# Layer 2's row stores issued from ScalarE's queue instead of SyncE's

## The chip, the cores and the metric

The kernel runs on one core of a Trainium2 chip. A core has five engines with an instruction stream each: TensorE (PE), VectorE (DVE), ScalarE (ACT), GpSimd (POOL) and SyncE (SP). They run on their own and meet at semaphores. Transfers between the chip's memory (HBM) and the core's (SBUF) are carried out by 16 DMA engines, but some engine must issue each transfer in its instruction stream; SyncE does little else. The metric is the device time of the whole program in microseconds (us), the median of several executions.

## The reference

A graph network of four layers over 12500 nodes and 200000 edges, sorted by destination. Each layer normalizes the node vectors, computes something per edge, reduces it over the edges of a node and adds the result to the nodes. The change is in layer 2, an attention layer:

```python
msg_src = node_input @ w_src + b_src
msg_dst = node_input @ w_dst
message = msg_src[edge_src] + msg_dst[edge_dst]
rad_w = _radial_mlp(edge_scalars, fc_w1, fc_b1, fc_w2, fc_b2, fc_w3, fc_b3)
message = message * edge_attr * rad_w
message = message @ w_sep + b_sep
msg_h = message.reshape(n_edges, H, AH + VH)
alpha = _smooth_leaky_relu(msg_h[:, :, :AH])
value = msg_h[:, :, AH:]
score = jnp.einsum('ehk,ahk->eh', alpha, alpha_dot)
att = _segment_softmax(score, edge_dst, n_nodes)[..., None]
out = jax.ops.segment_sum(value * att, edge_dst, num_segments=n_nodes)
```

## The kernel before

`layer2_edges` works through the 200704 (padded) edges in 392 groups of 512. One pass of the software pipeline, here called a slot, advances every stage by one group. `pipelined4` gets, for each engine, a list of (stage, lag): in slot m the engine runs each listed stage, in the order of the list, for group m minus its lag. So the list is the order of the engine's instructions, and nothing reorders it. The loop body holds eight slots (WIDE). The first 24 slots are written out ahead of the loop, 360 run in 45 iterations of it on SyncE (46 iterations on the others), and the rest (8 more, and 15 that drain the pipeline) are written out behind it.

A group goes this way. SyncE loads the edge attributes (L1539, two groups at a time), the places of destination rows in a window of the table and the edge weights (L1548, two groups at a time), and masks (L1563, four groups at a time). For windows it reads four row numbers out of SBUF into a register (L1570) and issues four loads of 128x128 (L1571). GpSimd gathers source rows (L1605). TensorE turns the attributes (L1784); ScalarE copies them out of PSUM (`attributes`, L1724); the radial MLP is a matmul, four activations on ScalarE (`mlp_activated`, L1730 to L1733) and a gating on VectorE (L1642). TensorE sums window and gathered rows (L1807, L1808), VectorE weights them (L1656, L1660). Then come the alphas (L1739, L1740 on ScalarE, L1667 on VectorE), the scores, the softmax' maxima and exponentials (L1748, L1754, every fourth slot), and the values, weighted on VectorE (L1709). TensorE's `join` (L1856) keeps the rows of each run of equal destinations that stand at its end, in the two PSUM tiles pJ and pK. ScalarE's `rows` (L1768 twice, L1769) copies them and the maxima to an SBUF tile `row` of 128x4x144 floats, 288 KB. SyncE's `store` (L1576) writes it to `edge_rows_2` in HBM.

There are two `row` buffers, so `rows` of a group waits for the store of the group two before (semaphores `st`). pK also holds the turned attributes, in its last quarter: TensorE turns new attributes only when the rows have been copied out, and joins only when the attribute copy is done.

The lags that matter: on SyncE `store` has lag 15 and stands first in the slot; on ScalarE `rows` has lag 14, and the order is narrow, weights, rows, mlp_activated, alphas, attributes, exponents. `rows` raises the semaphore `s_row`, and `store`, TensorE's `attributes` and its `join` wait for it.

Of the kernel before, what the change touches and what calls it, by code (L numbers as in the profile page):

```python
# [24 lines left out]
ds = bass.ds  # L25

P = 128
TPG = 4
G = TPG * P
# [7 lines left out]
WIDE = 8  # L37
# [36 lines left out]
def nth8(i, b, less=0):  # L74

    return i * WIDE + (b + 1 - less)
# [27 lines left out]
def pipelined4(eng, n, lags, deepest, peel_last=False, width=SLOTS):  # L104


    extra = (deepest + width - 1) // width
    end = n - 1 if peel_last else n
    for i in range(min(end, extra + 1)):
        stages(i, n, lags, width)  # L110
    if end > extra + 1:
        with eng.Fori(extra + 1, end) as i:
            stages(i, n, lags, width)
    for i in range(end, n + extra):
        stages(i, n, lags, width)
# [1343 lines left out]
def layer2_edges(k, a, plain, out_rows):  # L1459
# [4 lines left out]
    nc, n = k.nc, k.EP // (WIDE * G)  # L1464
# [7 lines left out]
    ldw, gs, st = ([k.sem(f"e2_{x}{b}") for b in range(4)] for x in ("windows", "gathered", "stored"))  # L1472
    DEEPEST = 15
# [6 lines left out]
    with ExitStack() as c, nc.Block() as block:  # L1480
# [13 lines left out]
        top, high, p = many(2, "top", [P, P]), many(2, "high", [P, P]), many(2, "p", [P, P])  # L1494
        ends, pvx, row = many(2, "ends", [P, TPG, P]), many(2, "pvx", [P, TPG, P + H]), many(2, "row", [P, TPG, W2COLS])
        x12, t12, mea, xa, ta = (one(x, [P, G]) for x in "x12 t12 mea xa ta".split())
        d, pm = one("d", [P, P]), many(2, "pm", [P, 2 * P])
# [16 lines left out]
        @block.sync  # L1514
        def _(sp):
            sep = a["L2_gnn_w_sep"].rearrange("c (h t v) -> t c h v", h=H, t=2)
            loads = [(w1[32 * j:32 * j + 32, j % 2, (lo, hi)[j // 2]], a["L2_gnn_fc_w1"]) for j in range(TPG)]
            for half in (lo, hi):
                loads += [(w2[half, half], a["L2_gnn_fc_w2"]), (w3[half, :], a["L2_gnn_fc_w3"]),
                          (b1[half], a["L2_gnn_fc_b1"].unsqueeze(1)), (b2[half], a["L2_gnn_fc_b2"].unsqueeze(1))]  # L1520
            loads += [
                      (wa[:].rearrange("p (h v) -> p h v", h=H), sep[0]), (wv[:].rearrange("p (h v) -> p h v", h=H), sep[1]),
                      (b3, a["L2_gnn_fc_b3"].unsqueeze(1)), (adot, a["L2_gnn_alpha_dot"].rearrange("o h v -> (h v) o"))]
            loads += [(ba[HV * h:HV * h + HV], a["L2_gnn_b_sep"][2 * HV * h:2 * HV * h + HV].unsqueeze(1)) for h in range(H)]
            sp.wait_ge(s_wch, 4)
            for to, of in loads:
                sp.dma_start(to, of).then_inc(s_ld, 16)
            sp.wait_ge(s_ld, 16 * len(loads))
            sp.sem_inc(s_made, 1)

            def attr_pair(i, b):
                if b % 2:
                    return
                padded = isinstance(i, int) and i == n - 1 and b >= 4
                e = slice((b - 4) * G, (b - 2) * G) if padded else ds(i * (WIDE * G) + b * G, 2 * G)
                if after8(i, b, 4):
                    sp.wait_ge(s_At, nth8(i, b + 1, 4))
                    k.settle(sp)
                sp.dma_start(attr[(b // 2) % 2][:], (k.EATT if padded else a["edge_attr_32"])[e, :].rearrange("(j p) f -> p j f", p=P)  # L1539
                             ).then_inc(lda[(b // 2) % 2], 16)  # L1540

            def line_pair(i, b, tile, table, used, loaded):
                if b % 2:
                    return
                if after8(i, b, 4):
                    sp.wait_ge(used, nth8(i, b + 1, 4))
                    k.settle(sp)
                sp.dma_start(tile[(b // 2) % 2][:], table[ds(i * (WIDE * G) + b * G, 2 * G)].partition_broadcast(P)  # L1548
                             ).then_inc(loaded[(b // 2) % 2], 16)

            def place_pair(i, b):
                line_pair(i, b, rel, k.REL, s_oh, ldr)

            def weight_pair(i, b):
                line_pair(i, b, ea, k.EA, s_mea, lde)

            def masks(i, b):
                if b % 4:
                    return
                if after8(i, b, WIDE):  # L1560
                    sp.wait_ge(s_high, quad(i, b, 2))
                    k.settle(sp)
                sp.dma_start(new[b // 4][:, 0:P], k.NEWP[ds(i * (2 * P) + (b // 4) * P, P), :]).then_inc(ldn[b // 4], 16)  # L1563

            def windows(i, b):
                if after8(i, b, 4):
                    sp.wait_ge(s_M, nth8(i, b, 4))
                    k.settle(sp)
                for j in range(TPG):
                    base = sp.value_load(k.base_row[0:1, ds(i * (WIDE * TPG) + (b * TPG + j), 1)], min_val=0, max_val=k.NP)  # L1570
                    sp.dma_start(win[b % 4][:, j, :], k.TB2[ds(base, P), :]).then_inc(ldw[b % 4], 16)  # L1571

            def store(i, b):
                e = ds(i * (WIDE * G) + b * G, G)
                sp.wait_ge(s_row, nth8(i, b))
                sp.dma_start(out_rows[e, :].rearrange("(j p) d -> p j d", p=P), row[b % 2][:]).then_inc(st[b % 4], 16)  # L1576

            pipelined4(sp, n, ((store, 15), (place_pair, 2), (windows, 3), (weight_pair, 4), (masks, 4), (attr_pair, 0)), DEEPEST,
                       peel_last=True, width=WIDE)
            for b in range(4):  # L1580
                sp.wait_ge(st[b], 32 * n)
# [134 lines left out]
        @block.scalar  # L1716
        def _(act):
            act.wait_ge(s_made, 4)

            def attributes(i, b):  # L1720
                act.wait_ge(s_At, nth8(i, b))
                if after8(i, b, 2):
                    act.wait_ge(s_p12, nth8(i, b, 2))
                act.copy(atT[b % 2][:], pAt).then_inc(s_atc, 1)  # L1724

            def mlp_activated(i, b):
                act.wait_ge(s_p12, nth8(i, b))
                if after8(i, b, 1):
                    act.wait_ge(s_a12, nth8(i, b, 1))
                act.activation(x12[:, first], p12[:, first], ACT.Identity, bias=b1)  # L1730
                act.activation(x12[:, second], p12[:, second], ACT.Identity, bias=b2)
                act.activation(t12[:, first], p12[:, first], ACT.Tanh, bias=b1h, scale=0.5)
                act.activation(t12[:, second], p12[:, second], ACT.Tanh, bias=b2h, scale=0.5).then_inc(s_t12, 1)  # L1733

            def alphas(i, b):
                act.wait_ge(s_al, nth8(i, b))
                if after8(i, b, 1):
                    act.wait_ge(s_z, nth8(i, b, 1))
                act.activation(xa[:], pA[:], ACT.Identity, bias=ba)  # L1739
                act.activation(ta[:], pA[:], ACT.Tanh, bias=bah, scale=0.5).then_inc(s_x, 1)  # L1740

            def exponents(i, b):
                if b % 4 != 3:
                    return
                act.wait_ge(s_d, quad(i, b))
                if after8(i, b, WIDE):
                    act.wait_ge(s_T, quad(i, b, 2))
                act.activation(p[b // 4][:], d[:], ACT.Exp).then_inc(s_e, 1)  # L1748

            def narrow(i, b):  # L1750
                if b % 4 != 3:
                    return
                act.wait_ge(s_T, quad(i, b))
                act.copy(pm[b // 4][:], pD[:, 0:2 * P]).then_inc(s_pm, 1)  # L1754

            def weights(i, b):
                act.wait_ge(s_pm, quad(i, b))
                if after8(i, b, 2):
                    act.wait_ge(s_J, nth8(i, b, 2))
                act.copy(pvx[b % 2][:, :, P:], heads_of(b, 0)).then_inc(s_w, 1)  # L1760

            def rows(i, b):
                act.wait_ge(s_J, nth8(i, b))
                if after8(i, b, 2):
                    i2, b2 = before8(i, b, 2)
                    act.wait_ge(st[b2 % 4], quad(i2, b2) * 16)
                for h in range(2):
                    act.copy(row[b % 2][:, 2 * h:2 * h + 2, 0:P + H], joined[h])  # L1768
                act.copy(row[b % 2][:, :, P + H:], heads_of(b, 1)).then_inc(s_row, 1)  # L1769

            pipelined4(act, n, ((narrow, 10), (weights, 13), (rows, 14), (mlp_activated, 3, 1), (alphas, 7), (attributes, 2), (exponents, 9)), DEEPEST,
                       width=WIDE)

        @block.tensor
# [512 lines left out]
```

## Time and profile before

| What | Value |
|---|---|
| Median of 3 executions | 11758.59 us (11757.1 to 11759.03) |
| The profiled execution | 11768.94 us |
| Its span, first to last instruction | 11767.2 us |
| Layer 2's edge stage | about 6390 to 9268 us |
| First and last row copy in it (L1768) | 6451.6 and 9264.4 us |
| Granted TensorE clock, mean of the span | 0.779 |
| Granted TensorE clock in layer 2's loop | 0.96 |
| DMA: packets, bytes | 2404940, 1809.66 MB |
| SyncE's DMA queue (q1) | 1259.16 MB, 39.0% of 16 engines' span |
| GpSimd's DMA queue (q0) | 463.57 MB, 22.1% |
| ScalarE's DMA queue (q10) | 84.15 MB, 2.9% |

The profile comes from one execution. Its views: busy time in chosen stretches; waits, with who waited for whom; instructions in order of time, where equal neighbours are merged and their number stands behind an x. In the order of time "SPq" and "ACTq" are the instructions that SyncE and ScalarE issue to a DMA queue; their duration is the issue, not the transfer. What stands in brackets is the time for which the engine was idle before the instruction, and what ended it. Times are us from the start of the span.

### The profile page before, as it was taken

How to read it: one execution, taken by the hardware profiler on the slowest of the kernel's cores; microseconds unless marked ns; L12 is line 12 of the kernel's file. 1: busy time of each engine (PE TensorE's matmuls, PEld its weight loads, DVE VectorE, ACT ScalarE, POOL GpSimd, SP SyncE). 2: the span in 40 equal slices, each digit the busy share in tenths (PEclk: the TensorE clock that was granted, in tenths of full speed). 3: DMA queues.
4: the chain of work that ended last, by engine and by line, in shares of the span. 5: the costliest groups of instructions: out<-in, count | busy, mean ns of one | idle time of the engine just before them, and what ended most of it. 6: DMA issues, size and time to landing. Idle time of an engine off the chain costs nothing. (4 is left out here: it accounts for less than half of the span.)

```text
span 11767.2 us, 229082 instructions
## 1 busy us (share of the span) xinstructions
PE 7585.5 (64%) x44602; PEld 6022.9 (51%) x44602; DVE 5922.6 (50%) x18650; ACT 3621.9 (31%) x9660; POOL 7759.3 (66%) x7071
## 2 busy tenths in 40 slices
PE   0499999988655555555515988888888633333334
PEld 0366666656555555555514777777777423333333
DVE  5433333345455555555565666666666662222224
ACT  3122222222233333333302555555555301111111
POOL 2477777763688888888825555555555447777776
PEclk9999999996677777777757999999999755555555
DMA  7277777761577878878884666666666435555554
GB/s 273 59 202 211 207 210 209 210 162 27 116 142 139 143 140 141 142 140 142 142 183 132 181 176 176 176 176 176 176 177 176 108 82 129 130 130 129 129 129 124
DMA packets 2404940, 1809.66 MB, mean 154 GB/s; under 512 B 486194, under 2 KB 2132075, under 8 KB 2404060
## 3 DMA queue, kind: packets, MB, share of 16 engines
q1 hardware_dynamic: 1821684, 1259.16, 39.0%
q0 software_dynamic: 400448, 463.57, 22.1%
q10 hardware_dynamic: 182498, 84.15, 2.9%
q14 instruction: 281, 2.30, 0.1%
q8 instruction: 29, 0.48, 0.0%
HBM read 1272.50 MB, written 539.95 MB: 154 GB/s over the span
## 5 line engine op out<-in xcount | busy, mean ns | idle before, releaser
L1267 POOL DMA_INDIRECT added<-e_py,e_to x1568 | 2456.7, 1567 | 498.5 <-issue 359.9
L1605 POOL DMA_INDIRECT e_got<-by_node,e_idx x1568 | 1589.1, 1013 | 1256.4 <-DVE e_idx L1634 745.9
L2133 POOL DMA_INDIRECT e_got<-by_node,e_idx x1568 | 1479.4, 943 | 583.4 <-issue 456.4
L776 POOL DMA_INDIRECT e_got<-by_node,e_idx x1568 | 1494.0, 953 | 489.3 <-issue 427.0
L1407 PE MATMUL e_pY<-e_mx,e_eq 128*128 128x130 f32 x3136 | 654.9, 373 | 1323.0 <-DVE e_mx L1344 1322.5
L1407 PEld LDWEIGHTS e_pY<-e_mx,e_eq 128*128 128x128 f32 x3136 | 567.4, 270 | 1377.5 <-issue 719.8
L2185 PE MATMUL e_pC<-ident,e_got 128*128 128x128 f32 x1568 | 435.4, 433 | 1284.7 <-DMA e_got<-by_node,e_idx 1284.7
L2185 PEld LDWEIGHTS e_pC<-ident,e_got 128*128 128x128 f32 x1568 | 280.3, 217 | 1439.8 <-issue 1222.9
L2153 DVE TENSOR_TENSOR_SCAN e_scan<-e_keep,e_scan,e_pC 128x512 f32<-128x512 bf16 x391 | 500.5, 1280 | 744.7 <-PE e_pT L2193 743.9
L1397 PE MATMUL e_pX<-e_win,e_oh 128*128 128x130 f32 x3136 | 819.6, 353 | 21.0 <-DMA e_win<-by_rank 21.0
L2170 ACT COPY e_row<-e_pT 128x512 f32<-128x512 f32 x392 | 229.8, 586 | 1821.9 <-PE e_pT L2193 1820.3
L1398 PE MATMUL e_pX<-s_by_node,e_low 128*128 128x104 f32 x3136 | 715.9, 319 | 0.0
L1397 PEld LDWEIGHTS e_pX<-e_win,e_oh 128*128 128x128 f32 x3136 | 654.7, 258 | 21.1 <-DVE e_low L1291 21.1
L1312 DVE TENSOR_TENSOR e_to<-e_away,src_col 128x4 int32<-128x4 f32 x392 | 64.6, 165 | 1155.5 <-DMA added<-e_py,e_to 1152.2
L1398 PEld LDWEIGHTS e_pX<-s_by_node,e_low 128*128 128x128 f32 x3136 | 639.4, 253 | 0.0
L1376 ACT ACTIVATE e_ee<-e_l 128x4 f32<-128x4 f32 x392 | 80.5, 205 | 1799.9 <-DVE e_l L1336 1762.1
L802 DVE TENSOR_TENSOR_SCAN e_scan<-e_new,e_scan,e_pB 128x512 f32<-128x512 bf16 x391 | 500.5, 1280 | 214.2 <-PE e_pT L859 94.5
L1807 PE MATMUL e_pMR<-e_oh,e_win 128*128 128x128 f32 x3136 | 600.3, 294 | 2.4 <-DVE e_mT L1660 2.4
L786 DVE COPY e_idx<-src_int 128x4 int32 (+1 forms) x392 | 74.6, 191 | 1011.4 <-DMA e_got<-by_node,e_idx 997.7
L844 PE MATMUL e_pA<-ident,e_got 128*128 128x128 f32 x3136 | 470.8, 298 | 142.8 <-DMA e_got<-by_node,e_idx 142.7
L840 PEld LDWEIGHTS e_pA<-e_oh,e_win 128*128 128x128 f32 x3136 | 387.5, 194 | 304.8 <-issue 292.8
L1807 PEld LDWEIGHTS e_pMR<-e_oh,e_win 128*128 128x128 f32 x3136 | 515.1, 206 | 23.5 <-issue 23.4
(345 smaller groups left out, 19737.5 us busy)
## 6 DMA issues: line engine op xcount, KB each, us to landing
edge_rows<-e_row SPq DMA_DIRECT2D x784, 256.0 KB, 2.6
e_rel<-rank_in_window SPq DMA_DIRECT2D x588, 256.0 KB
e_win<-by_rank SPq DMA_DIRECT2D x2352, 64.0 KB
edge_rows<-e_row SPq DMA_DIRECT2D x392, 288.0 KB
e_srow<-src_float SPq DMA_DIRECT2D x196, 512.0 KB
e_ea<-w_padded SPq DMA_DIRECT2D x196, 512.0 KB
e_win<-by_rank SPq DMA_DIRECT2D x1176, 65.0 KB
e_got<-by_node,e_idx POOLq DMA_INDIRECT x4704
```

What stands on the lines that cost most here:

```text
L776: pool.indirect_dma_start(out=got[b][:, j, :], out_offset=None, in_=plain, in_offset=bass.IndirectOffsetOnAxis(ap=idx[b][:, j:j + 1], axis ...
L802: dve.tensor_tensor_scan(out=scan[b % 2][:], data0=new[b // 2][:, (b % 2) * G:(b % 2 + 1) * G], data1=pB[b % 2][:], op0=ALU.add, op1=ALU.m ...
L844: last = pe.matmul(pA[b % 2][:, at], got[b][:, j, :], k.ident[:], start=False, stop=(j == TPG - 1))
L1267: pool.indirect_dma_start(out=k.ADD[b % SETS * TPG + j], out_offset=bass.IndirectOffsetOnAxis(ap=to[b][:, j:j + 1], axis=0), in_=py[b][:, ...
L1397: pe.matmul(bank[:, j % H, 0:W1COLS], oh[b % 2][:, at], win[b][:, j, :], start=True, stop=True)
L1398: last = pe.matmul(bank[:, j % H, W1COLS:], low[b % 2][:, at], k.S1[:], start=True, stop=True)
L1407: last = pe.matmul(pY[b % 2][j // H][:, j % H, :], eq[b][:, j, :], mx[b % 2][:, j, :], start=True, stop=True)
L1605: pool.indirect_dma_start(out=got[b % 4][:, j, :], out_offset=None, in_=plain, in_offset=bass.IndirectOffsetOnAxis(ap=idx[b % 4][:, j:j + ...
L1807: pe.matmul(pM[:, j // 2, to], win[b % 4][:, j, :], oh[b % 4][:, at], start=True, stop=False)
L2133: pool.indirect_dma_start(out=got[b][:, j, :], out_offset=None, in_=plain, in_offset=bass.IndirectOffsetOnAxis(ap=idx[b][:, j:j + 1], axis ...
L2153: dve.tensor_tensor_scan(out=scan[b][:], data0=keep[b][:], data1=pC[b][:], op0=ALU.mult, op1=ALU.add, initial=0.0 if first else scan[1 - b ...
L2185: last = pe.transpose(pC[b][:, j * P:(j + 1) * P], got[b][:, j, :], k.ident[:])
```

## The change

`store` is taken out of SyncE's list and put into ScalarE's, with the same transfer and the same semaphores, behind `mlp_activated` and with lag 14 instead of 15. So it is issued in the slot in which its rows are copied, by the engine that copies them. It waits for `s_row` as before, which is now ScalarE waiting for its own copies. The last wait of the stage, for all stores, stays on SyncE.

```diff
--- before.py
+++ after.py
@@ -1570,12 +1570,7 @@
                     base = sp.value_load(k.base_row[0:1, ds(i * (WIDE * TPG) + (b * TPG + j), 1)], min_val=0, max_val=k.NP)
                     sp.dma_start(win[b % 4][:, j, :], k.TB2[ds(base, P), :]).then_inc(ldw[b % 4], 16)
 
-            def store(i, b):
-                e = ds(i * (WIDE * G) + b * G, G)
-                sp.wait_ge(s_row, nth8(i, b))
-                sp.dma_start(out_rows[e, :].rearrange("(j p) d -> p j d", p=P), row[b % 2][:]).then_inc(st[b % 4], 16)
-
-            pipelined4(sp, n, ((store, 15), (place_pair, 2), (windows, 3), (weight_pair, 4), (masks, 4), (attr_pair, 0)), DEEPEST,
+            pipelined4(sp, n, ((place_pair, 2), (windows, 3), (weight_pair, 4), (masks, 4), (attr_pair, 0)), DEEPEST,
                        peel_last=True, width=WIDE)
             for b in range(4):
                 sp.wait_ge(st[b], 32 * n)
@@ -1768,7 +1763,12 @@
                     act.copy(row[b % 2][:, 2 * h:2 * h + 2, 0:P + H], joined[h])
                 act.copy(row[b % 2][:, :, P + H:], heads_of(b, 1)).then_inc(s_row, 1)
 
-            pipelined4(act, n, ((narrow, 10), (weights, 13), (rows, 14), (mlp_activated, 3, 1), (alphas, 7), (attributes, 2), (exponents, 9)), DEEPEST,
+            def store(i, b):
+                e = ds(i * (WIDE * G) + b * G, G)
+                act.wait_ge(s_row, nth8(i, b))
+                act.dma_start(out_rows[e, :].rearrange("(j p) d -> p j d", p=P), row[b % 2][:]).then_inc(st[b % 4], 16)
+
+            pipelined4(act, n, ((narrow, 10), (weights, 13), (rows, 14), (mlp_activated, 3, 1), (store, 14), (alphas, 7), (attributes, 2), (exponents, 9)), DEEPEST,
                        width=WIDE)
 
         @block.tensor
```

On SyncE, in the loop body, second slot: the mask and attribute loads, the store, and the register load of the next window. `e2_row0` is one of the two row buffers, `e2_attr0` one of the two attribute buffers. Before:

```order
L1563 DMA e2_new1<-new_run_by_head 128x128
L1537 ISA
L1539 ISA
L1539 DMA e2_attr0<-in_edge_attr_32_dram 128x8x32
L1575 REGISTER_ALU
L1576 ISA
L1576 DMA edge_rows_2<-e2_row0 128x4x144
L1567 REGISTER_ALU
L1570 ISA
L1570 TENSOR_LOAD base_row
```

and now:

```order
L1563 DMA e2_new1<-new_run_by_head 128x128
L1537 ISA
L1539 ISA
L1539 DMA e2_attr0<-in_edge_attr_32_dram 128x8x32
L1567 REGISTER_ALU
L1570 ISA
L1570 TENSOR_LOAD base_row
```

The store, with its address arithmetic and its wait, is gone from between the attributes and the windows; the numbers of the lines stay.

On ScalarE, in the loop body, the first slot: the last of the row copies, the four MLP activations (`e2_x12`, `e2_t12`), and the first alpha activation. Before:

```order
L1769 COPY e2_row1<-e2_pm0 128x4x8
L1730 ACTIVATE e2_x12<-e2_p12,e2_cols 128x256
L1731 ACTIVATE e2_x12<-e2_p12,e2_cols 128x256
L1732 ACTIVATE e2_t12<-e2_p12,e2_cols 128x256
L1733 ACTIVATE e2_t12<-e2_p12,e2_cols 128x256
L1736 REGISTER_ALU
L1739 ACTIVATE e2_xa<-e2_pA,e2_cols 128x512
```

and now, where the same lines have numbers five lower:

```order
L1764 COPY e2_row1<-e2_pm0 128x4x8
L1725 ACTIVATE e2_x12<-e2_p12,e2_cols 128x256
L1726 ACTIVATE e2_x12<-e2_p12,e2_cols 128x256
L1727 ACTIVATE e2_t12<-e2_p12,e2_cols 128x256
L1728 ACTIVATE e2_t12<-e2_p12,e2_cols 128x256
L1769 ISA
L1769 DMA edge_rows_2<-e2_row1 128x4x144
L1731 REGISTER_ALU
L1734 ACTIVATE e2_xa<-e2_pA,e2_cols 128x512
L1735 ACTIVATE e2_ta<-e2_pA,e2_cols 128x512
```

The store, with its wait (the row ISA ahead of it), stands between the fourth MLP activation and the alphas, and so also ahead of the attribute copy that follows them. On TensorE nothing moves; on VectorE and GpSimd only line numbers change.

## Rows read from the trace of the kernel before

**Rows 1.** Stretches of layers 2, 0: PE, PEld, DVE, ACT, POOL, clock, DMA, GB/s
```profile
6520.00:9150.00 2630.00, 2342.07 (x17735) 1868.57 (x17734) 1680.72 (x3139) 1401.79 (x4126) 1451.69 (x1433) 0.96 0.66 176
2000.00:2200.00 200.00, 184.91 (x952) 120.84 (x950) 74.10 (x119) 47.34 (x80) 151.32 (x159) 0.95 0.77 209
```

**Rows 2.** Waits, 6450 to 9230 us: total, times, longest; the last is SyncE's queue
```profile
ACT e_row L1768 <- DMA edge_rows<-e_row: 872.0, 210, 8.2
...
ACT e_row L1768 <- PE e_pK L1856: 292.6, 154, 4.3
...
DVE e_mea L1656 <- DMA e_ea<-w_padded: 82.8, 38, 3.3
...
SPq L1576 <- ACT e_row L1769: 1.4, 4, 0.5
```

**Rows 3.** Order of time, SyncE's queue, one loop iteration of layer 2 and its edges
```profile
7508.59 0.41 SPq L1576 DMA_DIRECT2D edge_rows<-e_row  x1
7510.01 4.07 SPq L1571 DMA_DIRECT2D e_win<-by_rank  x4
7517.16 0.40 SPq L1576 DMA_DIRECT2D edge_rows<-e_row  x1
7517.92 0.35 SPq L1548 DMA_DIRECT2D e_rel<-rank_in_window  x1
...
7525.46 0.38 SPq L1539 DMA_DIRECT2D e_attr<-in_edge_attr_dram  x1
7526.11 0.41 SPq L1576 DMA_DIRECT2D edge_rows<-e_row  x1
7527.53 3.90 SPq L1571 DMA_DIRECT2D e_win<-by_rank  x4
7531.69 0.41 SPq L1576 DMA_DIRECT2D edge_rows<-e_row  x1
7532.35 0.34 SPq L1548 DMA_DIRECT2D e_rel<-rank_in_window  x1
...
7568.43 4.03 SPq L1571 DMA_DIRECT2D e_win<-by_rank  x4
7575.71 0.40 SPq L1576 DMA_DIRECT2D edge_rows<-e_row  x1
```

**Rows 4.** Order of time, ScalarE, the same stretch
```profile
7505.36 0.23 ACT L1769 COPY e_row<-e_pm 128x32 f32<-128x32 f32 x1
...
7513.66 0.39 ACT L1768 COPY e_row<-e_pJ 128x272 f32<-128x272 f32 x1 [4.98 <-DMA edge_rows<-e_row]
...
7519.81 0.39 ACT L1768 COPY e_row<-e_pJ 128x272 f32<-128x272 f32 x1 [1.09 <-DMA edge_rows<-e_row]
...
7558.51 0.39 ACT L1768 COPY e_row<-e_pJ 128x272 f32<-128x272 f32 x1 [4.40 <-DMA edge_rows<-e_row]
...
7560.27 0.50 ACT L1733 ACTIVATE e_t<-e_p,e_cols 128x256 f32<-128x256 f32 x1
...
7561.77 0.32 ACT L1724 COPY e_atT<-e_pK 128x128 f32<-128x128 f32 x1
...
7563.70 0.39 ACT L1768 COPY e_row<-e_pJ 128x272 f32<-128x272 f32 x1 [1.49 <-PE e_pK L1856]
```

**Rows 5.** The page's costliest groups: layer 2's gathers on GpSimd
```profile
L1605 POOL DMA_INDIRECT e_got<-by_node,e_idx x1568 | 1589.1, 1013 | 1256.4 <-DVE e_idx L1634 745.9
```

**Rows 6.** Order of time, SyncE's queue, slots ahead of the first store
```profile
6406.86 3.61 SPq L1571 DMA_DIRECT2D e_win<-by_rank  x4
...
6411.70 3.60 SPq L1571 DMA_DIRECT2D e_win<-by_rank  x4
```

**Rows 7.** Order of time, ScalarE and its queue, edge loop of layer 0
```profile
1999.99 0.60 ACT L816 ACTIVATE e_hid<-e_pA 128x512 f32<-128x512 f32 x1 [1.94 <-PE e_pA L844]
2001.12 1.47 ACTq L730 DMA_DIRECT2D e_win<-by_rank  x2
2003.11 0.59 ACT L823 COPY e_row<-e_pT 128x512 f32<-128x512 f32 x1 [2.52 <-issue]
```

## The prediction

> **What bounds the kernel now.** Start with the stage that the change touches. The table by stretch shows for the edge loop of layer 2 that no engine is full in the ordinary sense: of 2630 us, weight loads fill 1869, VectorE 1681, ScalarE 1402, GpSimd 1452, and the DMA engines are busy 0.66 of the time at 176 GB/s [rows 1]. So the question is which wait ends last in a slot (a slot is one group of 512 edges; the loop makes eight of them per iteration).
>
> The waits say that ScalarE's copy of the joined rows (L1768) waited 872.0 us in 210 slots for the store that was to free its buffer, 4.15 us each, and only 292.6 us for TensorE. It is the longest wait of the stage. The opposite wait, SyncE's store for ScalarE's rows (L1576), is 1.4 us in all [rows 2]. SyncE therefore never waits: it comes to its stores late because it is busy.
>
> SyncE's own order of time shows how busy. One loop iteration runs from the store at 7517.16 to the same store at 7575.71: 58.55 us for eight slots, 7.32 a slot [rows 3]. Nearly all of that is issuing: four window loads take 3.9 us (each needs a register load first), and every other transfer takes 0.33 to 0.41 plus 0.25 to 0.36 of address arithmetic. The one long hole is between the last window load of an iteration, which ends at 7514.08, and the store at 7517.16: 3.1 us at the loop's branch. The next iteration repeats it (7572.46 to 7575.71). **SyncE's instruction stream is the bound of this stage**, 7.32 us a slot, and everything else follows it.
>
> What would the others need? Where ScalarE's row copy was released by TensorE and not by a store, the distance to the copy before is 5.19 us (7558.51 to 7563.70) [rows 4]. This cycle runs: row copies, four MLP activations, two for the alphas, the attribute copy (7561.77 to 7562.09), then TensorE's join, then the next row copy, 1.6 us after the attribute copy. GpSimd is busy 1589.1 us in 392 slots, 4.05 each, and of its 1256.4 us idle 745.9 is waiting for VectorE's indices; without that wait it needs (1589.1 + 510.5) / 392 = 5.4 a slot [rows 5].
>
> **The change, part by part.**
>
> 1. SyncE loses one store a slot. The issue is 0.41 us. With it goes one of the two gaps beside it. Window to store to place load: 7531.43, 7531.69 to 7532.10, 7532.35, that is 0.26 + 0.41 + 0.25; what remains is one gap of 0.25, so 0.66 is saved. Attributes to store to windows: 7525.84, 7526.11 to 7526.52, 7527.53; what remains is the longer gap of 1.01, since the first window's register load is in it, so 0.68 is saved. Some have a wider gap, such as 7517.56 to 7517.92 (0.36) behind the branch, so an iteration saves between 8 x 0.66 = 5.3 and 8 x 0.77 = 6.2 us. I take 5.6, nearer to the plain slots, which are the most. The loop has 45 iterations: 252 us. The unrolled slots ahead of and behind the loop that hold stores and window loads are 9 + 8 = 17, at 0.66: 11 us. The first 15 slots issue no store now and the last 15 issue only stores, at the pace of the rows; both stay. **Sum: 263 us**, and the slot becomes (58.55 - 5.6) / 8 = 6.62 us.
>
> 2. Could the saved time be larger? Before the first store SyncE makes a slot with windows and places in 4.84 us (6406.86 to 6411.70), with window blocks of 3.61 and 3.60 [rows 6], against 3.90 in the loop. That code is unrolled, with fixed addresses, so I put the difference on address arithmetic and not on the stores, and book nothing; it is the low end of the range.
>
> 3. ScalarE gains the store: a wait for its own row copies, 0.41 us of issue, and address work. The row copies have ended by then: L1769 ends four activations earlier, so the wait is nothing. Cost on ScalarE: at the least zero, if the issue goes out while the fourth activation (0.50 us) still runs. At the most, the nearest row is layer 0, where ScalarE issues two window loads between activations: the engine is idle 2.52 us, of which 1.47 is the pair of issues and 0.52 is from their end to the next copy [rows 7]. Taking away the second of the pair (1.47 - 0.35 = 1.12, with 0.35 for one issue as in [rows 3]) leaves 1.40 us for one, still with a register load that a store doesn't have. 0.35 + 0.52 = 0.87 is closer. I take 0.7, between that and zero, because nothing but the queue's order keeps the issue behind the activations. Who is behind it: the alphas (VectorE's L1667 needs them, not urgent) and the attribute copy, on which the join waits. The MLP activations are ahead of it, so VectorE's gating (L1642) is not touched. The cycle of 5.19 becomes 5.19 + 0.7 = 5.89, plus, every fourth slot, the exponential and its copy; taken at 0.39 each like a row copy, that is 0.2 on average: 6.09. That is below 6.62, so the whole cost is covered by the time in which ScalarE would wait for SyncE anyway. Without that cover it would cost 0.7 x 392 = 274 us, more than the gain.
>
> 4. The buffer wait moves. Now a store is issued more than a slot late: the rows that end at 7505.59 go out at 7517.16, and the copy two rows on waits until 7519.81 [rows 3, 4]. In the change the store goes out some 2 us behind its rows. The slowest landing that these rows show is 7508.59 to 7513.66, 5.1 us [rows 3, 4]; the buffer is asked for two slots after the copy, some 11 us after the issue. So the wait of L1768 for a DMA goes away. What is late next is the other things SyncE delivers in order, windows, places, the edge weights (VectorE waits 82.8 us for those already [rows 2]) and attributes, all at SyncE's new pace.
>
> 5. Bytes don't change. At 6.62 a slot the DMA engines stand at 0.66 x 7.32 / 6.62 = 0.73; layer 0 runs at 0.77 and 209 GB/s [rows 1], so there is room. GpSimd's 5.4 and the weight loads, 1869 us over some 360 slots = 5.2, fit too.
>
> A rule speaks against the change. SyncE's rows show the issue itself as what fills its time. The Trainium skill (DMA: Bandwidth & Descriptors, "Issuing engines are not separate DMA queues") says that transfers issued by different engines run on the same 16 DMA engines, and that spreading them saves only the sequencer's time, "usually small relative to the DMA itself". By the rule's usual case the sum would be near nothing; by the trace, the sequencer's time is the bound, and the sum is 263.
>
> **The rivals.**
>
> *The cycle through ScalarE takes over.* If the store costs ScalarE 1.40 us, the cycle is 5.19 + 1.40 + 0.2 = 6.79, and with SyncE's uneven slots (the hole of 3.1 us at the branch must be caught up) up to 7.0. Gain 0.53 to 0.32 a slot over 360: 191 to 115 us, 11568 to 11644. For it: the store sits ahead of the attribute copy, which ends last before the join. Against: 1.40 includes a register load.
>
> *More than forecast.* If window blocks and gaps get shorter without stores in SyncE's ring, the cycle of 6.1 to 6.4 bounds the slot: 0.9 to 1.2 x 360 = 330 to 430 us, 11330 to 11430. For it: 3.61 against 3.90. Against: part 2.
>
> *No change.* The transfers are the bound: the wait is for landing, which takes 5.1 us in the slow case, and SyncE only looks full because it is held by the transfers. The change then moves the issue and nothing else, 11735 to 11782. The page's rule above is this rival. Against: the store at 7517.16 landed in 2.65 us or less (7519.81), so landing isn't slow by itself, no transfer is waited for by SyncE, and layer 0 moves 209 GB/s.
>
> *Slower.* ScalarE's queue stops for its store as it does in layer 0, 2.52 us, each slot, with the alphas and the attribute copy behind: 5.19 + 0.2 + 2.52 = 7.91 against 7.32, 0.59 x 360 = +212, 11971. It decides from 7.32 - 5.39 = 1.93 us of cost per store. Against: that idle time holds two issues and register loads.
>
> **How the numbers follow.** The profiled execution took 11768.94 us, its span 11767.2, the median is 11758.6, 0.09% less; a difference of 263 is the same on both. Forecast: 11758.6 - 263 = 11496, with its own range 11456 (6.2 per iteration, 279 + 11, and 12 more for shorter gaps) to 11530. Chances: forecast 0.60, ScalarE's cycle 0.18, more 0.05, no change 0.08, slower 0.09. The range of 8 in 10 holds the forecast, the first rival and the near edge of the second: 11420 to 11650. A difference of 0.2% (23.5 us) is about what a measurement of this kernel can tell from none. Faster by over that: 0.60 + 0.18 + 0.05 = 0.83; within it 0.08; slower 0.09.
>
> **What would show it.** SyncE's iteration of eight slots at 52.5 to 53.3 us, still without waits and with the hole of 3 us at the branch; L1768's wait for the DMA gone; the wait for TensorE or an unnamed wait in its place, some 1 us a slot; ScalarE's gap between the fourth activation and the alphas at 0.7 us or less. The forecast is wrong if SyncE shows waits for compute (then another cycle took over, and the distance between row copies gives its length), or if window blocks change their length, or if ScalarE's gap ahead of the alphas is over 1.2 us.

## The result

The changed kernel takes 11391.4 us (median of 4 executions, 11382.8 to 11402.5) against 11758.1 for the kernel before: ratio 0.9685, 95% interval 0.9673 to 0.9697, 367 us less. The forecast was 263 less, 11496, and its range ended at 11420. Direction and place were right, the size was not: 104 us more came off than the sum allows, and 29 more than the range. The experiments below ran in three later rounds, in which the kernel before took 11764.2, 11763.0 and 11759.3 us; a ratio to before is always that of its own round.

All of it lies in layer 2's edge loop. First and last row copy of the changed kernel, in the list of instructions that touch the tile `row`:

```profile
L1763 ACT COPY e_row<-e_pJ x392: 386/386/388, 6449.8 to 8883.0; 128x272 f32<-128x272 f32 x196
...
L1769 ACTq DMA_DIRECT2D edge_rows<-e_row x392: 378/384/453, 6450.7 to 8883.9; - x196
```

That is 2433.2 us from first to last, where it was 6451.6 to 9264.1, 2812.5: 379.3 less, and the profiled span fell by the same 379.3 (11767.2 to 11387.9). (The medians differ by 367, since the profiled execution before was 10 us above its median.)

### The profile page after: what moved, and what is told of

Read it like the earlier page. It is cut to its first block and busy times, and to the rows that moved or that the text cites. A ratio compares the mean times of both kernels' runs of the same rounds, so it can differ in the third digit from the quotient of the medians.

```text
span 11387.9 us, 228740 instructions
## 1 busy us (share of the span) xinstructions
PE 7471.2 (66%) x44602; PEld 5949.4 (52%) x44602; DVE 5913.3 (52%) x18650; ACT 3645.1 (32%) x9660; POOL 7768.1 (68%) x7071
## 5 line engine op out<-in xcount | busy, mean ns | idle before, releaser
L1807 PE MATMUL e_pMR<-e_oh,e_win 128*128 128x128 f32 x3136 | 555.2, 279 | 2.5 <-DVE e_mT L1655 2.1
L1366 ACT ACTIVATE e_squares<-e_srow,e_minus_src 128x128 f32<-128x128 f32 x1568 | 501.9, 400 | 22.7 <-DMA e_srow<-src_float 22.2
```

Of the source, the lines that this page charges most:

```text
L1366: last = act.activation(squares[:, j, :], pair(srow, b)[:, j * P:(j + 1) * P], ACT.Square, bias=minus[:, ds(t + j, 1)])
L1807: pe.matmul(pM[:, j // 2, to], win[b % 4][:, j, :], oh[b % 4][:, at], start=True, stop=False)
```

## The profile after

The table of waits, 6450 to 8850 us of the changed kernel, which answers to [rows 2]; line numbers are five lower up to L1764:

```profile
ACT e_row L1763 <- PE e_pK L1856: 740.5, 377, 3.5
...
DVE e_mea L1651 <- DMA e_ea<-w_padded: 83.5, 34, 3.8
```

The row copies' wait for a store, 872.0 us before, has no row any more; all their waiting is for TensorE's join. SyncE's own table of waits is empty for this stretch, as it was before but for 1.4 us.

SyncE's queue in order of time, which answers to [rows 3]. The branch of the loop is between 7518.81 and 7519.52:

```profile
7514.95 3.86 SPq L1571 DMA_DIRECT2D e_win<-by_rank  x4
7519.52 0.33 SPq L1548 DMA_DIRECT2D e_rel<-rank_in_window  x1
7521.56 3.87 SPq L1571 DMA_DIRECT2D e_win<-by_rank  x4
7525.68 0.33 SPq L1548 DMA_DIRECT2D e_ea<-w_padded  x1
...
7565.14 3.85 SPq L1571 DMA_DIRECT2D e_win<-by_rank  x4
7569.71 0.33 SPq L1548 DMA_DIRECT2D e_rel<-rank_in_window  x1
```

Here is the surprise. An iteration takes 7569.71 - 7519.52 = 50.19 us, not 52.5 to 53.3, and the hole at the branch, 3.1 us in [rows 3], is 0.71. Over all iterations between 6560 and 8750 us the means are 3.06 before and 0.72 now. The window blocks are as long as before (3.86 against 3.90). And a line of the profile's page that the prediction doesn't use has changed, the queue named "instruction". Before and after:

```profile
q14 instruction: 281, 2.30, 0.1%
```

```profile
q14 instruction: 61, 0.50, 0.0%
```

The kernel before fetched 220 packets more, of 8 KB each by their bytes (1.8 MB / 220), some five for each of the 45 loop iterations. The packed trace has the times of these packets. Each of the 38 holes between 6560 and 8750 us of the kernel before has one packet in it (that of [rows 3] at 7515.36 us), and each iteration has five; in the changed kernel there is none between 6561 and 8783 us. The share of the DMA engines' time is nothing, but SyncE stands still while its next instructions are on the way.

ScalarE, in order of time, a slot whose row copy was released by TensorE (compare [rows 4]):

```profile
7523.96 0.39 ACT L1763 COPY e_row<-e_pJ 128x272 f32<-128x272 f32 x1 [0.31 <-PE e_pK L1856]
7524.24 0.39 ACT L1763 COPY e_row<-e_pK 128x272 f32<-128x272 f32 x1
7524.52 0.23 ACT L1764 COPY e_row<-e_pm 128x32 f32<-128x32 f32 x1
7524.83 0.47 ACT L1725 ACTIVATE e_x<-e_p,e_cols 128x256 f32<-128x256 f32 x1
7524.98 0.40 ACTq L1769 DMA_DIRECT2D edge_rows<-e_row  x1
7525.21 0.47 ACT L1726 ACTIVATE e_x<-e_p,e_cols 128x256 f32<-128x256 f32 x1
...
7527.42 0.30 ACT L1719 COPY e_atT<-e_pK 128x128 f32<-128x128 f32 x1
...
7529.78 0.39 ACT L1763 COPY e_row<-e_pJ 128x272 f32<-128x272 f32 x1 [1.95 <-PE e_pK L1856]
```

The store stands behind four activations in the program, but goes out 0.15 us after the first of them has begun: the queue hands activations on to the engine and issues the transfer while they run. The second starts 0.38 us behind the first, and no activation of the row has idle time in front of it. It is so in the other slots too (0.15 us in the median of 348). The store costs ScalarE no time that these rows show.

## Was it the hole? Two experiments that bring it back, one that takes it away

Theory A: SyncE's loop body is refetched at the branch when it lies badly in the instruction store, and the change cured that by making the body shorter and moving it. Theory B: the hole belonged to the store, the first instruction behind the branch.

**e1**, the changed kernel with filler where the store stood. `settle` is a semaphore increment on which nobody waits:

```diff
+            def pad(i, b):
+                for _ in range(3):
+                    k.settle(sp)
+
-            pipelined4(sp, n, ((place_pair, 2), (windows, 3),
+            pipelined4(sp, n, ((pad, 15), (place_pair, 2), (windows, 3),
```

> The changed kernel, with three semaphore increments (17 ns each) put into every SyncE slot where the store used to stand: 24 more instructions in the loop body and nothing that waits. Theory A (the 3 us hole at SyncE's loop branch is a refetch of instructions, and the change removed it because the body got shorter or moved): the hole comes back, DMA queue 14 goes from 61 packets to about 280, time 11391 + 45 x 2.4 to 3.2 = 11500 to 11535. Theory B (the hole belonged to the store, the first instruction behind the branch): no hole, at most 45 x 24 x 0.017 = 18 us more, 11391 to 11410, queue 14 stays near 61.

Measured: 11588.6 us (11581.6 to 11598.1), 197 more than the changed kernel. Queue 14 is back at 282 packets, and SyncE's order of time shows 4.13 us at the branch (7560.82 to 7564.95):

```profile
7556.99 3.83 SPq L1571 DMA_DIRECT2D e_win<-by_rank  x4
7564.95 0.34 SPq L1548 DMA_DIRECT2D e_rel<-rank_in_window  x1
```

No store and no wait is there. Theory B falls. The size was beyond what A expected (109 to 144), for two reasons. The hole is 3.78 us in the mean, 3.06 more than in the changed kernel. And the filler isn't as cheap as the expectation has it: an increment takes 17 ns, but in the trace of e2 the next one starts 58 ns after it. 21 of the 24 stand outside the hole, 1.2 us an iteration; 45 x (3.06 + 1.2) is 192.

**e2**, the kernel before, its body untouched, with 64 increments once ahead of SyncE's pipeline, 3.7 us in all by the trace (the expectation says 1.1):

```diff
+            for _ in range(64):
+                k.settle(sp)
             pipelined4(sp, n, ((store, 15), (place_pair, 2),
```

> The kernel before, stores on SyncE, with 64 semaphore increments (1.1 us once) ahead of SyncE's pipeline in layer 2, so that the same loop body stands 64 instructions further on in the queue. Theory A with position (the body must lie within few blocks of the instruction store): the hole goes, queue 14 falls from 281 packets to about 60, 11758 - 45 x 3 = 11623, 11610 to 11640. Theory A by length alone: nothing moves, 11758 to 11762. Theory B: nothing moves.

Measured: 11635.5 us (11627.6 to 11641.6), ratio to before 0.9890 (0.9874 to 0.9907). Instructions were added, none taken away, and the kernel is 129 us faster than before in the same round (11764.2). Queue 14 has 62 packets, and the branch, between windows and store, takes 0.68 us:

```profile
7517.12 4.06 SPq L1571 DMA_DIRECT2D e_win<-by_rank  x4
7521.86 0.41 SPq L1576 DMA_DIRECT2D edge_rows<-e_row  x1
7522.63 0.34 SPq L1548 DMA_DIRECT2D e_rel<-rank_in_window  x1
7524.33 3.86 SPq L1571 DMA_DIRECT2D e_win<-by_rank  x4
```

**e3**, the changed kernel with 48 increments at the same place.

> The changed kernel with 48 semaphore increments ahead of SyncE's pipeline in layer 2. Theory A with position: the body may now lie across one more block; the hole comes back and the time is 11490 to 11530, queue 14 at about 280 packets. Theory A by length alone, and theory B: 11391 to 11394, queue 14 at about 61.

Measured: 11621.0 us (11616.0 to 11625.8), 230 more than the changed kernel. 282 packets, and 5.06 us at the branch (7509.59 to 7514.65):

```profile
7505.76 3.83 SPq L1571 DMA_DIRECT2D e_win<-by_rank  x4
7514.65 0.34 SPq L1548 DMA_DIRECT2D e_rel<-rank_in_window  x1
```

That is beyond the 11490 to 11530 that was expected for a hole of 3 us. In the mean of e3's iterations the hole is 5.44 us against 0.72 in the changed kernel, and 45 x 4.72 = 212 of the 230. The position of the body decides 230 us, with the same body. Theory A by length alone falls too.

**e9**, the kernel before with 16 increments in place of e2's 64:

> The kernel before with 16 instead of 64 semaphore increments ahead of SyncE's pipeline in layer 2. If only the position of the body counts, in blocks of a few hundred instructions, a small shift mostly leaves it across the same edge: the hole stays, queue 14 at about 281, 11755 to 11765, or, if the hole gets longer as in the shifted changed kernel, up to 11860. Rival (any added instruction ahead of the loop cures it): 11620 to 11650.

Measured: 11763.3 us (11755.5 to 11771.8), ratio 1.0002 (0.9992 to 1.0011), 282 packets. It isn't the presence of filler that helps.

SyncE's instruction records show where the edges lie. A loop iteration has 333 instructions before and 301 in the changed kernel. Besides the hole, the kernel before pauses for 0.35 to 0.40 us at the same three places of each of 40 iterations, after the 41st, the 169th and the 297th instruction behind the branch: 128 apart, or one packet of 8 KB if an instruction has 64 bytes. The first of them makes the gap between windows and edge weights 0.64 us, where it is 0.24 in the next pair:

```profile
7519.53 3.88 SPq L1571 DMA_DIRECT2D e_win<-by_rank  x4
7524.05 0.34 SPq L1548 DMA_DIRECT2D e_ea<-w_padded  x1
...
7533.91 3.83 SPq L1571 DMA_DIRECT2D e_win<-by_rank  x4
7537.98 0.33 SPq L1548 DMA_DIRECT2D e_ea<-w_padded  x1
```

The pauses move with the body. In e9, 16 instructions further on, they come after 25, 153 and 281, in e1 after 23, 151 and 279, and in e3 after 2, 130 and 258. That of e3 also tells why its hole is the longest: a second stop, of about 2 us, comes two instructions behind the branch and falls into the hole. Every kernel with a hole (before, e1, e3, e4, e5, e9) has three such edges inside its body; e2 and the changed kernel have no pause at all. Where their edges would be can be counted. From the stage's first attribute load to the loop body are 598 instructions before, 589 in the changed kernel (nine unrolled stores fewer) and 662 in e2. So the edges are at 50, 178 and 306 in the changed kernel, the third behind its end at 301, and at 105 and 233 in e2. A body across three edges is fetched again in each iteration, one across two isn't. By this count, an inference and not a run, the change needed both of its effects: 301 instructions in the old place would still reach over 297, and 333 in the new one over 306.

The Trainium skill has a mechanism for this (Runtime: NRT & Kernel Launch, "Instruction fetch mechanics"): for most engines the instruction memory is refilled in blocks of 256 instructions and holds two of them, and a taken branch to a block outside that window stalls until a DMA has fetched it. The traces agree: packets in the holes, and in every kernel with a hole two edges 256 instructions apart inside the body (41 and 297 before), so that it lies in three blocks. They don't single out 256 as the size of a block, since edges 128 apart fit them too.

## What was SyncE's share?

With e2 the parts separate. Before to e2 is the refetch, hole and pauses: 129 us, by the traces 58.70 against 55.76 us an iteration in the mean. From e2 (11635.5) to the changed kernel (11391.4), neither with a hole, is what moving the stores gives: 244 us, where the sum said 263; an iteration goes from 55.76 to 50.43 us, 5.3 less where 5.6 was forecast. The split depends on the order. With a refetch left in, moving the stores gives 143 us (e3 against before), and there the refetch is the costlier one.

**e4**, stores of odd groups on ScalarE, of even groups on SyncE:

```diff
+            def store_even(i, b):
+                if b % 2:
+                    return
+                ...
             def store(i, b):
+                if b % 2 == 0:
+                    return
```

> Stores of groups with an odd number in the loop body on ScalarE, behind the MLP's activations; those of even groups stay first in SyncE's slot. SyncE sheds four stores of 0.68 us an iteration, 2.7 us. If the hole stays: 11758 - 45 x 2.7 = 11636. If it goes too: 45 x 5.7 = 257 less, 11500. The rival by which landing, not SyncE, was the bound: half of the gain of 367 or less without any change in queue 14, 11575 or more. ScalarE's wait for a store should remain on every second row copy only.

Measured: 11679.0 us, ratio 0.9930 (0.9913 to 0.9946), 281 packets, and a hole of 2.98 us (7530.52 to 7533.50):

```profile
7525.91 4.61 SPq L1571 DMA_DIRECT2D e_win<-by_rank  x4
7533.50 0.34 SPq L1548 DMA_DIRECT2D e_rel<-rank_in_window  x1
```

With the hole in place half the stores give 85 us, not the 122 of the sum. Some window blocks have grown (4.61 here, 4.2 in others, against 3.9); why, the trace doesn't tell, and it stays open. In the mean they are 3.99 us against 3.87 before, eight times 0.12 an iteration, 43 us over the loop: as much as is missing. ScalarE's wait for a store remains, as expected, on about every second copy (156 of some 320 up to 8800 us).

**e5**, the kernel before with four row buffers instead of two, so that landing can't hold the row copies:

```diff
-        ... many(2, "row", [P, TPG, W2COLS])
+        ... many(4, "row", [P, TPG, W2COLS])
-                if after8(i, b, 2):
-                    i2, b2 = before8(i, b, 2)
+                if after8(i, b, 4):
+                    i2, b2 = before8(i, b, 4)
```

> The kernel before with four row buffers instead of two, so that the row copies wait for the store of the group four before. Nothing moves on SyncE. Theory A (SyncE's instruction stream was the bound and the 872 us wait for landed stores only its symptom): the wait is gone from the table, SyncE's iteration stays at 58.5 us, time 11745 to 11775. Rival (landing was the bound): at least half of the 872 us comes back, 11320 or less.

Measured: 11759.0 us, ratio 0.9997 (0.9988 to 1.0007). The longest wait of the stage is gone from the table and the time hasn't moved by 0.1%. The waiting has only changed its names (6450 to 8800 us):

```profile
ACT e_row L1768 <- PE e_pK L1856: 787.3, 320, 6.0
...
DVE e_mea L1656 <- issue: 436.0, 109, 7.2
...
PE e_pK L1784 <- DMA e_attr<-in_edge_attr_dram: 225.3, 110, 5.0
DVE e_mea L1656 <- DMA e_ea<-w_padded: 166.4, 40, 5.4
```

Now VectorE and TensorE wait for what SyncE issues late. An iteration takes 58.63 us in the mean, as before. The 872 us were a symptom, and the rival by which landing was the bound falls.

**e10**, e2 (before, without the hole) with the edge weights issued ahead of the windows:

```diff
-... (windows, 3), (weight_pair, 4), ...
+... (weight_pair, 4), (windows, 3), ...
```

> The kernel before, shifted by 64 so that it has no hole, with the edge weights ahead of the windows: what e7 changed, but with the stores still on SyncE. Theory A (with the stores SyncE's stream is the bound at 6.9 us a slot, and order within it gives nothing): 11625 to 11645. Rival (what helped in e7 was the earlier weights by themselves): about 50 us less than e2's 11635, 11585.

Measured: 11555.3 us (11552.8 to 11564.4), 80 less than e2. My expectation missed, and the order of time shows where. In e2 the gap from a place load to the windows, which begin with a register load, is 1.2 to 1.4 us (7522.63 + 0.34 to 7524.33, above), and that from the windows to the weights 0.25: 1.52 a pair in the mean. In e10 the weights' issue stands in the first gap, and what is left of it is 0.24 and 0.93 (7518.43 to 7519.36), 1.26 a pair in the mean:

```profile
7517.52 0.34 SPq L1548 DMA_DIRECT2D e_rel<-rank_in_window  x1
7518.10 0.33 SPq L1548 DMA_DIRECT2D e_ea<-w_padded  x1
7519.36 3.86 SPq L1571 DMA_DIRECT2D e_win<-by_rank  x4
```

That is 0.26 us less for each of 196 pairs, 51 us. The window blocks are shorter too, 3.86 against 3.93 us in the mean, 27 us for 392 of them: 78 in all, and 80 were measured. What got shorter is the register load itself: the one behind the place load takes 0.58 us in the median of e2, the one in the same place in e10, now behind the weights' issue, 0.28. SyncE waits for nothing in either, so it is still the bound, but its stream has no fixed length. Why a register load takes longer in one place than in another wasn't tried.

## What did it cost ScalarE, and what is the bound now?

**e6**, the store directly behind the row copies:

```diff
-... (rows, 14), (mlp_activated, 3, 1), (store, 14), (alphas, 7), ...
+... (rows, 14), (store, 14), (mlp_activated, 3, 1), (alphas, 7), ...
```

> The changed kernel with ScalarE's store directly behind the row copies, ahead of the MLP activations. Same instructions on every engine. Theory C (behind the activations the store costs ScalarE nothing, because the issue goes out while queued activations run; directly behind its own rows it must wait until they are done, and the activations wait behind it): 0.4 to 0.7 us more in the cycle through TensorE, which is 5.8 to 5.9 beside a slot of 6.2, so 0.1 to 0.4 us a slot, 11430 to 11540. Rival (place doesn't matter): 11385 to 11400.

Measured: 11396.4 us (11392.8 to 11397.2), the changed kernel's time. The mechanism of theory C is there, its price isn't:

```profile
7500.56 0.23 ACT L1764 COPY e_row<-e_pm 128x32 f32<-128x32 f32 x1
7500.96 0.38 ACTq L1769 DMA_DIRECT2D edge_rows<-e_row  x1
7501.44 0.48 ACT L1725 ACTIVATE e_x<-e_p,e_cols 128x256 f32<-128x256 f32 x1 [0.65 <-ACT e_row L1764]
```

ScalarE now idles 0.65 us before the activations, but it had slack later in the slot: its wait for TensorE's join is 1.50 us a time here (557.6 us in 371 times up to 8800 us) and 1.97 in the changed kernel (727.7 in 370). So "behind the MLP's activations" is a place where the store is free, and not what makes the change work.

**e7**, the changed kernel with the edge weights ahead of the windows, e10's edit:

> The changed kernel with SyncE's edge weights issued ahead of the four window loads of their slot, some 5 us earlier. Theory D (the slots of 7.1 us in the changed kernel come from VectorE waiting for edge weights, some 217 us in the table of waits): those slots go, 0.1 to 0.25 us a slot, 11290 to 11350. Rival (windows or attributes are then late by what the weights gained, or TensorE's own cycle is the bound): 11380 to 11400.

Measured: 11340.8 us (11337.3 to 11344.0), 51 less than the changed kernel; ratio to before 0.9643 (0.9627 to 0.9659). The gain is as expected, the reason only in part. VectorE's waits for edge weights, 134.1 us without a name and 83.5 for the DMA in the changed kernel, are gone from the table. But the slots of 7.1 us are all still there, and the time came off the slots around them, which take 6.13, 7.11, 6.11 and 5.83 us in turn in the mean of the changed kernel:

```profile
7503.93 0.39 ACT L1763 COPY e_row<-e_pJ 128x272 f32<-128x272 f32 x1 [0.31 <-PE e_pK L1856]
...
7509.76 0.39 ACT L1763 COPY e_row<-e_pJ 128x272 f32<-128x272 f32 x1 [1.96 <-PE e_pK L1856]
...
7515.59 0.39 ACT L1763 COPY e_row<-e_pJ 128x272 f32<-128x272 f32 x1 [1.96 <-PE e_pK L1856]
...
7522.69 0.39 ACT L1763 COPY e_row<-e_pJ 128x272 f32<-128x272 f32 x1 [3.24 <-PE e_pK L1856]
...
7528.62 0.39 ACT L1763 COPY e_row<-e_pJ 128x272 f32<-128x272 f32 x1 [0.23 <-PE e_pK L1856]
```

The distances are 5.83, 5.83, 7.10 and 5.93, and the long one holds the scores on TensorE, which come every fourth slot. By the profile, which models the ends of matmuls, TensorE fills this stretch without a gap; here are 6520 to 8800 us of e7 (the columns are those of [rows 1]):

```profile
6520.00:8800.00 2280.00, 2280.00 (x18279) 1851.95 (x18278) 1741.25 (x3234) 1460.59 (x4250) 1516.18 (x1478) 1.00 0.76 208
```

The sum of the four is 24.69, 6.17 a slot: TensorE's own order of work is the bound of e7 (e11 tests it). The changed kernel itself has (8883.0 - 6449.8) / 391 = 6.22, e7 (from the same kind of list) 6.11 with the ends of the pipeline in it. In the changed kernel SyncE and TensorE pace the stage nearly alike. SyncE's table of waits (6450 to 8800 us) is empty in e7 as well, so an empty table alone doesn't make an engine the bound.

**e8**, the changed kernel with the fourth window load of each group, register load included, on ScalarE behind the store:

```diff
-                for j in range(TPG):
+                for j in range(TPG - 1):
                     base = sp.value_load(...)
+            def last_window(i, b):
+                ...
+                base = act.value_load(...)
+                act.dma_start(win[b % 4][:, TPG - 1, :], ...)
```

> The changed kernel with the fourth window load of each group, its register load included, moved to ScalarE behind the store. SyncE sheds 1.18 us a slot. Theory E (SyncE still paces the changed kernel at 6.2 us a slot, and ScalarE issues behind queued activations at no cost): the slot falls to TensorE's 5.85, 11391 - 392 x 0.37 = 11246, 11240 to 11290. Rival (the register load holds ScalarE for its 1.2 us, with alphas and attribute copy behind it): cycle 6.5 to 7.0, 11500 to 11700. Queue 14 at about 61 in either case.

Measured: 11353.1 us (11349.7 to 11353.4), 38 less than the changed kernel, neither theory's number. ScalarE does pay for a register load, 0.53 us of idle time before the alphas here and 0.39 in the median, and it is covered as in e6:

```profile
7503.20 0.35 ACTq L1776 DMA_DIRECT2D e_win<-by_rank  x1
7503.68 0.69 ACT L1734 ACTIVATE e_xa<-e_pA,e_cols 128x512 f32<-128x512 f32 x1 [0.53 <-issue]
```

The floor is 6.17 and not the 5.85 of my expectation, which had left out the slot with the scores.

**e11**, e7 and e8 together:

> e7 and e8 together. In e7 the row copies already follow each other at 5.83, 5.83, 7.11 and 5.92 us, the slot of 7.11 being the one in which TensorE also computes scores: TensorE's own order is the bound, 6.17 a slot. Theory F: nothing more to gain, 11330 to 11350. Rival (SyncE still costs something): 11300 or less.

Measured: 11350.4 us (11348.5 to 11353.8), at the upper end of what was expected: with TensorE as the bound, taking more from SyncE gives nothing. SyncE has time to spare here, it waits 376 us for VectorE up to 8800 us (216.6 and 159.8), and the kernel is no faster than e7, the fastest version found.

## Why the prediction was wrong, point by point

*What bounds the kernel.* Right: SyncE's instruction stream, and the 872 us only its echo (e5). Its list of busy times leaves out the largest in the row that it reads, TensorE's 2342 of 2630 us [rows 1]. That didn't enter the sum, but TensorE is what bounds the stage next.

*Part 1, the sum.* The store's own share was sized well, 263 against 244. The step that failed is the sentence on the hole: I read the 3.1 us at the branch out of the rows and carried it over as fixed ("still without waits and with the hole of 3 us at the branch"). It was not fixed. It belongs to the fetching of SyncE's instructions, depends on length and position of the loop body, and went away as the body became 32 instructions shorter and began nine earlier: 129 us by e2, where the sum had 0. 244 + 129 = 373, beside 367 measured; the 6 between them are the difference of the kernel before in two rounds, and no test of the split. The gap of 0.36 us "behind the branch" was the loop's own, but wider gaps in the same order of time (7523.41 to 7524.05) were pauses of the refetch, a sign that the trace of the kernel before already held.

*Part 2.* I asked whether more could be saved and looked at window blocks. They stayed at 3.87 before and 3.86 after in the median. The rival "more than forecast" named the right region (11330 to 11430) for a wrong reason, and its 0.05 was for that reason; its bound of 6.1 to 6.4 us a slot is where the stage ended, at 6.22.

*Part 3, ScalarE's cost.* Booked 0.7, measured none. The upper bound from layer 0 (1.40) was far too high for this place: e6 shows 0.65 for a store in a bad place, e8 0.53 for a window load with its register load. The cycle of 5.19 was also wrong, in the other direction: it was taken behind a row copy that a late store had held up, and TensorE had probably gone on in the meantime. Distances of 5.19 occur only in kernels where copies wait for stores (before, e2, e4, e9, e10); in the loops of the changed kernel, e1, e3, e6, e7, e8 and e11 none is under 5.82. Row copies that follow each other freely are 5.83, 5.93 or 7.10 us apart. My 6.09 lies near the 6.17 of e7 by luck: the cycle was too short, the cost of the store too high, and the two errors nearly cancel.

*Part 4.* The wait of L1768 for a store went, as said; the one for TensorE in its place is nearly 2 us a slot (740.5 us in 377 times), where "some 1 us" was forecast. "Next late is what else SyncE delivers" held only in part: e7 gains 51 us by one such order, and then TensorE is the bound.

*Part 5.* Said 0.73 of DMA time; 0.76 and 204 GB/s were measured, at the shorter slot, with no sign of a limit:

```profile
6520.00:8800.00 2280.00, 2255.75 (x17936) 1812.85 (x17938) 1690.62 (x3169) 1438.90 (x4170) 1478.78 (x1450) 1.00 0.76 204
```

*The rule against the change.* The Trainium skill's rule (DMA: Bandwidth & Descriptors, "Issuing engines are not separate DMA queues") is that another issuing engine saves only the sequencer's time, usually small beside the transfer. The trace agrees, 0.41 us of issue beside landings that [rows 3, 4] put at 2.65 and 5.1 us at most, and here that time was the bound all the same.

*What would show it.* None of the three signs of a wrong forecast came (waits on SyncE, other window blocks, a gap over 1.2 us on ScalarE). They watched the wrong things: of what was to be seen if the forecast was right, the iteration of 52.5 to 53.3 us and the hole of 3 us failed, and the hole did the damage.

## What to carry to other kernels

An instruction stream is a resource with a length and a position. When a queue that only issues transfers shows no waits, suspect it as the bound (e7 shows that it need not be), and look at each hole in it. One that recurs once per loop iteration, beside hundreds of packets on the instruction queue, was a refetch here, and a handful of instructions more, fewer or merely moved can be worth as much as the edit under study. So a change that touches the length of a loop body is compared with a shifted version too, before its gain is given to the idea behind it. And a wait, however long in the table, is a cause only if the time falls when it is taken away.

## What the runs showed of the hardware that was not expected

- With a refetch the hole at a loop's branch was 3.1 us in the mean (before, e4), 3.8 (e1) or 5.4 (e3), with three pauses of 0.35 to 0.40 us in the body, 128 instructions apart (in e3 the first is the second stop in the hole), and some 220 extra packets on the instruction queue; without it the branch took 0.7 us. The same body could be on either side by 48 or 64 increments ahead of the loop (e2, e3), and not by 16 (e9). Bodies of 301 to 333 instructions were refetched when three of the 128-instruction edges lay inside them.
- A semaphore increment on SyncE takes 17 ns, but a row of 64 starts one every 58 ns (e2).
- A register load on SyncE takes 0.27 us in most cases, 0.58 behind the place load (median of e2), and up to 1.35 in the changed kernel (L1570). The cause is open.
- ScalarE's queue issued a transfer 0.15 us after the first of four queued activations had begun, with no idle time between them; directly behind copies that the transfer had to wait for, it left 0.65 us (e6).
- The granted TensorE clock in layer 2 is 0.96 in [rows 1], with the hole, and 1.00 in the changed kernel and e7, where TensorE is busy for 0.99 and all of the stretch. Its effect on the time wasn't separated.
